# Attention and shared experts in one loop over 64 tiles of 128 tokens

**Profile.** One profiled execution on the slowest core, in us unless ns is written; L12 is line 12 of the kernel. 1 busy time (PEld: TensorE's weight loads), 2 busy tenths in 40 slices (PEclk: granted clock), 3 DMA queues, 4 the chain that ended last, 5 costly groups with the idle time before them and its releaser, 6 DMA issues.

```text
span 1436.0 us, 51817 instructions
## 1 busy us (share of the span) xinstructions
PE 1212.7 (84%) x20920; PEld 966.8 (67%) x20921; DVE 994.9 (69%) x2033; ACT 681.7 (47%) x1145; POOL 265.0 (18%) x252
## 2 busy tenths in 40 slices
PE   2587888787979898888888897989797997999996
PEld 1466667666757676667766675767576776788875
DVE  5865756766766766676776675767576776788885
ACT  2143535453535454545453544444444545666663
POOL 4010101000000010101010101010101017777775
PEclk9787989898989998989998999999898999999999
DMA  4111212121212121212121202021201044444442
GB/s 162 55 39 39 67 40 68 39 69 39 69 39 68 40 69 39 69 39 69 40 68 39 69 32 68 32 68 32 68 18 61 3 96 126 124 138 143 143 134 59
DMA packets 74994, 96.23 MB, mean 67 GB/s; under 512 B 19708, under 2 KB 58912, under 8 KB 74788
## 3 DMA queue, kind: packets, MB, share of 16 engines
q1 hardware_dynamic: 62388, 63.57, 13.9%
q0 software_dynamic: 12400, 29.42, 6.9%
HBM read 58.76 MB, written 36.29 MB: 66 GB/s over the span
## 4 chain that ended last, share of the span: by engine, by line
PE 71%; issue 15%; DVE 5%; DMA 5%; POOL 2%; SPq 1%; ACT 0%; another core or an unknown queue 0%; POOLq 0%; ACTq 0%; DVEq 0%
PE bank L548 9%; PE bank L549 8%; PE bank L550 8%; PE bank L501 6%; PE bank L515 6%; PE bank L573 5%; PE bank L487 4%; PE bank L575 4%; PE bank L574 4%; PE bank L703 4%; PE bank L716 2%; PE bank L598 2%; DMA out_rows<-sb_arena,sb_idx 2%; DMA sb_idx<-slot_table 2%; PE bank L529 1%
## 5 line engine op out<-in xcount | busy, mean ns | idle before, releaser
L383 POOL DMA_INDIRECT slot_table<-sb_tokid,sb_slot x64 | 63.0, 984 | 1066.1 <-DVE sb_slot L1137 989.0
L802 ACT ACTIVATE sb_hid_hi<-sb_arena 128x512 fp32r<-128x512 f32 x128 | 80.9, 632 | 225.5 <-PE bank L575 211.5
L1072 DVE TENSOR_TENSOR sb_arena<-bank,sb_silu 128x512 f32<-128x512 f32 x128 | 88.3, 690 | 112.8 <-PE bank L550 110.2
L501 PE MATMUL bank<-sb_arena 32*16 32x32 f32 x8192 | 97.4, 196 | 68.5 <-issue 57.5
L501 PEld LDWEIGHTS bank<-sb_arena 32*16 32x16 f32 x8192 | 82.4, 94 | 99.2 <-issue 97.9
L762 ACT ACTIVATE sb_arena<-sb_arena 128x512 f32<-128x512 f32 x64 | 40.4, 631 | 224.6 <-DVE sb_arena L1020 218.6
L1077 DVE TENSOR_TENSOR sb_hid_lo<-sb_arena,sb_hid_hi 128x512 fp32r<-128x512 f32 x128 | 86.0, 672 | 79.7 <-ACT sb_hid_hi L802 79.6
L515 PEld LDWEIGHTS bank<-sb_arena 32*16 32x16 f32 x8192 | 78.9, 92 | 66.5 <-issue 66.0
L515 PE MATMUL bank<-sb_arena 32*16 32x32 f32 x8192 | 90.2, 194 | 38.1 <-issue 37.2
L797 ACT ACTIVATE sb_silu<-bank 128x512 f32<-128x512 f32 x128 | 76.5, 598 | 96.7 <-PE bank L550 80.8
L548 PE MATMUL bank<-sb_y_hi,sb_gate_hi 128*128 128x512 f32 x256 | 119.8, 468 | 0.2 <-DVE sb_y_lo L1064 0.2
(11 more groups left out here) (155 smaller groups left out, 2785.2 us busy)
## 6 DMA issues: line engine op xcount, KB each, us to landing
sb_arena<-in_xT SPq DMA_DIRECT2D x16, 512.0 KB, 3.4
sb_base<-in_x SPq DMA_DIRECT2D x16, 512.0 KB, 4.1
routed_rows<-sb_ys SPq DMA_DIRECT2D x16, 512.0 KB, 5.1
y_rows<-sb_ys SPq DMA_DIRECT2D x16, 512.0 KB, 6.4
routed_rows<-sb_base SPq DMA_DIRECT2D x16, 512.0 KB, 3.0
sb_e_gu<-in_gate_up SPq DMA_DIRECT2D x15, 512.0 KB, 4.5
sb_e_down<-in_down SPq DMA_DIRECT2D x16, 256.0 KB, 5.6
sb_demod_b<-demod_rows SPq DMA_DIRECT2D x15, 256.0 KB, 4.9
```

What stands on the lines that cost most here:

```text
L501: last = mm(ps_s[32 * q:32 * q + HEADS, 32 * pr:32 * pr + 32], keysum[32 * q:32 * q + 32, HEADS * pr:HEADS * (pr + 1)], keyT[32 * q:32 * q ...
L1072: v.tensor_tensor(hid[:, :], ps_up[:, :], silu[:, :], ALU.mult).then_inc(sem("hid_ready"), 1)
```

**Old kernel.**

| | before |
|---|---|
| median of 3 runs | 1433.19 us (1429.46 to 1442.18) |
| span of the profiled execution | 1436.0 us |
| TensorE busy | 1212.7 us (84%) |
| VectorE busy | 994.9 us (69%) |
| ScalarE busy | 681.7 us (47%) |
| GpSimd busy | 265.0 us (18%) |
| chain that ended last, TensorE | 71% |
| chain that ended last, "issue" | 15% |

**Computes.**

```python
def modulated_linear(x, s, aff_w, aff_b, w, b):
    style = s @ aff_w.T + aff_b
    w_mod = w[None] * style[:, None, :]
    demod = rsqrt(sum(w_mod * w_mod, axis=2) + EPS)
    return einsum('bni,boi->bno', x, w_mod * demod[:, :, None]) + b

kx = modulated_linear(x, s, k_aff_w, k_aff_b, k_w, k_b).reshape(B, N, 16, 16)   # q = k = v
A = softmax(einsum('bnhd,bnjd->bnhj', kx, kx) / 4)            # each token, among its 16 heads
mix = einsum('bnhj,bnjd->bnhd', A, kx).reshape(B, N, 256)
out = modulated_linear(mix, s, o_aff_w, o_aff_b, o_w, o_b)
top = top_1(out @ router_w.T)                                 # one expert, sigmoid of its logit
routed = (up * silu(gate)) @ down[expert]                     # input scaled by that score
shared = (silu(out @ sh_gate.T) * (out @ sh_up.T)) @ sh_down.T
result = x + shared + routed
```

**Modification.** Each engine now has a `period` per tile of 128 tokens: the shared experts of tile `i`, the second half of the attention of tile `i + 1` and the first half of that of tile `i + 2`. The shared products hold the tokens as the stationary side and stream the weights, 256 gate and 256 up columns at once in four groups `g`; the hidden rows are turned on TensorE before the down product, whose sum comes out as rows. The output projection is one float32 product instead of three. All expert weights are loaded within the loop, base and ys have two buffers of a batch each, and the token numbers are advanced right behind each chunk's choice. The routed loop keeps its work. The core of the diff:

```diff
-            def product(bk, hi, lo, j, f):
-                for k in range(KT):
-                    if j == 0 and f is not None:
-                        wait(pe, "y_lo_ready", KT * f + k + 1)
-                    mm(bk[:, :], hi[:, j, k, :], y_hi[:, k, :], start=(k == 0), stop=False)
-                    mm(bk[:, :], hi[:, j, k, :], y_lo[:, k, :], start=False, stop=False)
-                    last = mm(bk[:, :], lo[:, j, k, :], y_hi[:, k, :], start=False, stop=(k == KT - 1))
-                return last
...
-                    for k in range(KT):
-                        mm(bk[:, :], wo_hi[:, k, cols], aT_hi[:, k, :], start=(k == 0), stop=False)
-                        mm(bk[:, :], wo_hi[:, k, cols], aT_lo[:, k, :], start=False, stop=False)
-                        last = mm(bk[:, :], wo_lo[:, k, cols], aT_hi[:, k, :], start=False, stop=(k == KT - 1))
...
                     for k in range(KT):
...
+                        last = mm(ps_t[:, cols], wo[:, k, cols], aT[:, k, :], start=(k == 0), stop=(k == KT - 1))
...
+            def shared_in(i, par, g):
+                if g == 0:
+                    wait(pe, "y_lo_ready", i + 1)
+                wait(pe, "hid_ready", G * i + g - 1)
+                for k in range(KT):
+                    for n, (a, w) in enumerate(((y_hi, gu_hi_w), (y_hi, gu_lo_w), (y_lo, gu_hi_w))):
+                        last = mm(ps_gu[g % 2][:, :], a[:, par, k, :], w[:, k, g, :],
+                                  start=(k == 0 and n == 0), stop=(k == KT - 1 and n == 2))
+                last.then_inc(sem("gu_done"), 1)
+            def shared_turn(i, g):
+                wait(pe, "hid_ready", G * i + g + 1)
+                wait(pe, "hid_lo_ready", G * i + g)
+                for j in range(JG):
+                    last = nc.tensor.transpose(ps_h[:, j * P:(j + 1) * P], hid[:, g % 2, j * P:(j + 1) * P], ident)
+                last.then_inc(sem("hT_done"), 1)
+            def shared_out(i, g):
+                wait(pe, "hid_lo_ready", G * i + g + 1)
+                if g == 0:
+                    wait(pe, "base_ready", i)
+                for j in range(JG):
+                    for n, (a, w) in enumerate(((hid_hi, down_hi), (hid_hi, down_lo), (hid_lo, down_hi))):
+                        last = mm(ps_acc[:, 0:F], a[:, g % 2, j, :], w[:, JG * g + j, :],
+                                  start=(g == 0 and j == 0 and n == 0), stop=(g == G - 1 and j == JG - 1 and n == 2))
+                last.then_inc(sem("down_done"), 1)
+            def period(i, par, b, now=True, after=True, attend_on=True, project_on=True, rank_of=None):
+                n, m = i + 1, i + 2
+                if now:
+                    shared_in(i, par, 0)
+                if after:
+                    shared_turn(i - 1, G - 1)
+                if project_on:
+                    project(m, b + 1, par)
+                if attend_on:
+                    attend(n)
+                if after:
+                    shared_out(i - 1, G - 2)
+                if now:
+                    shared_in(i, par, 1)
+                    shared_turn(i, 0)
+                if attend_on:
+                    turn(n)
+                if after:
+                    shared_out(i - 1, G - 1)
+                if rank_of is not None:
+                    route_rank(rank_of)
+                if now:
+                    shared_in(i, par, 2)
+                    shared_turn(i, 1)
+                if attend_on:
+                    out_linear(n)
+                if project_on:
+                    gram(m)
+                if now:
+                    shared_out(i, 0)
+                if attend_on:
+                    route_in(n, project_on)
+                if now:
+                    shared_in(i, par, 3)
+                    shared_turn(i, 2)
+                    shared_out(i, 1)
 
...
+            with pe.Fori(1, NCHUNK - 1) as c:
+                with pe.Fori(CB * c, CB * c + CB) as b:
+                    for par in range(BT):
+                        period(BT * b + par, par, b)
+                route_rank(c)
...
+            def period(c, p, now=True, after=True, attend_on=True, project_on=True):
+                i = TILES * c + p
+                n, m = i + 1, i + 2
+                nb, npar, nt = CB * c + (p + 1) // BT, (p + 1) % BT, (p + 1) % TILES
+                if now:
+                    silus(i, 0)
+                if after:
+                    hid_high(i - 1, G - 1)
+                if now:
+                    silus(i, 1)
+                    hid_high(i, 0)
+                if attend_on:
+                    aT_copy(n, nb, (p + 1) // BT % CB, npar)
+                if now:
+                    silus(i, 2)
+                    hid_high(i, 1)
+                if attend_on:
+                    yT_copy(n, (p + 1) // BT % CB)
+                    y_high(n, npar)
+                if project_on:
+                    exps(m)
+                if attend_on:
+                    score_exp(n, nt)
+                if now:
+                    silus(i, 3)
+                if attend_on:
+                    ys_copy(n, nb, (p + 1) // BT % CB, npar, nt)
+                if now:
+                    hid_high(i, 2)
...
+            def period(c, p, now=True, after=True, attend_on=True, project_on=True, next_on=True):
+                i = TILES * c + p
+                n, m = i + 1, i + 2
+                npar, nt = (p + 1) % BT, (p + 1) % TILES
+                lb, lbpar = CB * c + (p + TILES - 1) // BT - CB, (p + TILES - 1) // BT % CB
+                if after:
+                    hidden(i - 1, G - 1)
+                    hid_low(i - 1, G - 2)
+                if p == 0 and after:
+                    place(c - 1)
+                if now:
+                    hidden(i, 0)
+                if after:
+                    hid_low(i - 1, G - 1)
+                if p == TILES - 1 and now:
+                    choose(c)
+                    if not (isinstance(c, int) and c == 0):
+                        next_ids(c)
+                if attend_on:
+                    normalise(n)
+                if project_on:
+                    keys(m)
+                if now:
+                    hidden(i, 1)
+                    hid_low(i, 0)
+                if project_on:
+                    values(m)
+                if not attend_on and now:
+                    place(c)
+                    list_tiles(1)
+                if after:
+                    sum_rows(i - 1, lb, lbpar, (p + 1) % BT)
+                if now:
+                    hidden(i, 2)
+                    hid_low(i, 1)
+                if not attend_on and now:
+                    list_tiles(2)
+                if next_on and p % BT == 1:
+                    modulate(CB * c + (p + BT + 1) // BT, (p + BT + 1) // BT % CB)
+                if project_on:
+                    soft(m)
+                if attend_on:
+                    y_low(n, npar)
+                    highest(n, nt)
+                if project_on:
+                    soft_turn(m)
+                if attend_on:
+                    score_of(n, nt)
...
+            def next_ids(f):
+                wait(dve, "slots_out", 16 * TILES * f)
+                wait(dve, "tokid_ready", f)
+                v.tensor_scalar(tokid[:, :], tokid[:, :], float(CHUNK), None, ALU.add)\
+                    .then_inc(sem("tokid_ready"), 1)
...
-                if not first_chunk:
...
-                    wait(dve, "slots_out", 16 * TILES * f)
-                    wait(dve, "tokid_ready", f)
-                    v.tensor_scalar(tokid[:, :], tokid[:, :], float(CHUNK), None, ALU.add)\
-                        .then_inc(sem("tokid_ready"), 1)
```

More of the change, by code:

```diff
@@ L20 @@
 KT = F // P
+NT = TOKENS // P
+BT = SEQ // P
 CHUNK = 512
@@ L27 @@
 JT = SF // P
+G = SF // F
+JG = JT // G
 NMOD = 6
@@ L34 @@
 EMPTY = TOKENS
[L35 to L38, removed]
+EXPERTS_IN = 16 * 2 * EXPERTS
 EPS = 1e-8
@@ L153, in build_program @@
         zT = sb("zT", [P, 32])
[L154 to L164, removed]
+        rz = sb("rz", [P, HEADS])
+        yT = sb("yT", [P, KT, P])
+        y_hi = sb("y_hi", [P, 2, KT, P], F32R)
+        y_lo = sb("y_lo", [P, 2, KT, P], F32R)
+        silu = sb("silu", [P, 2, F])
+        hid = sb("hid", [P, 2, F])
+        hid_hi_base = -(-nc.sbuf_base // 32) * 32
+        hid_hi = sb("hid_hi", [P, 2, JG, P], F32R)
+        hid_lo = sb("hid_lo", [P, 2, JG, P], F32R)
+        base = sb("base", [P, 2, BT, F])
+        ys = sb("ys", [P, 2, BT, F])
         top = sb("top", [P, TILES])
@@ L275, in load_slots, with load_demod @@
                 sp.dma_start(idx[:, u:u + 1], slot_table[bass.ds(at, P), :]).then_inc(sem(f"idx_in{u}"), 16)
[L277 to L285, removed]
+            def load_demod(b):
+                wait(sp, "wkb_ready", b)
+                sp.dma_start(demod_b, demod_rows[bass.ds(b, 1), :].partition_broadcast(P))\
+                    .then_inc(sem("demod_in"), 16)
@@ new lines, in load_xt, with load_base, store_base @@
```

(220 more changed lines are left out.)

575 lines of the change are left out of this document (172 added, 403 removed).

**Predicted.** TensorE and the way its work is fed were taken to bound the kernel. A start of 63 us, 64 tiles at 16.4 us (1,050) and 251 us behind them gave 1,364; predicted 1,365 us, range 1,285 to 1,450.

**Effect.** Faster: a run takes 2.8% less time than it did.

| | before | after |
|---|---|---|
| median | 1431.33 us (1429.44 to 1442.18, 4 runs) | 1395.97 us (1393.1 to 1405.57, 4 runs) |
| ratio to before | | 0.972, 95% interval 0.964 to 0.980 |
| span of the profiled execution | 1436.0 us | 1394.4 us |
| first shared product starts | 83.0 us | 47.9 us |
| last shared product starts | 1187.4 us | 1138.4 us |

The change is faster by 2.8% by this ratio, by 2.5% by the quotient of the medians. In the two traces 41.6 us went: 35.1 before the first shared product, 13.9 between the first and the last and 1.5 in the routed loop; 8.9 came back between the last shared and the first routed product. These stretches do not hold the same work in both: the attention of two and a half tiles, which stood ahead of the first shared product, now lies behind it.

The account below looks back on a forecast made before the run.

Parts of the forecast that it names:

- spacing the batches of small attention products: In the tile loop: wide products around each batch, some now 3 us apart, cut the loss per tile from 4.4 to 2.1 us.
- The loss per tile: TensorE's tile loop: 2.1 us instead of 4.4, about 1.2 for a waiting turn, 0.9 for issue and half rate.
- The work: TensorE's products and turns in one tile of the loop, estimated at 14.3 us against 13.4 before the change.
- the 64 tiles: The whole tile loop: 16.4 us per tile, 1,050 us in all.
- The turn behind the exponential: In each tile, the turn that waits for the fourth hidden group behind the exponential: about 1.2 us lost.
- The start: Ahead of the loop: first shared product at 63 us, after two tiles of attention instead of four.
- The part behind the shared experts: After the shared experts end, at about 1,185 us before the change: the remaining 251 us of the span stay.
- The feared 18.5 us per tile: Tile loop: VectorE's order, the score chain and issue gaps give about 1,500 us; slower by over 1% had chance 0.19.

**Why the prediction was right in its direction and wrong in its reason.**

- **The main cause of the outcome: TensorE's loop body of two tiles is not read again on each pass.** The kernel before has a body of one chunk, four tiles, and its instruction queue moved 3.11 MB in 190 packets; the changed kernel moved 0.51 MB in 31. Between 200 and 1,050 us it moved 142 packets before and none after. With TensorE's body alone written out for four tiles, in the same order, the queue moved 192 packets in all and the kernel took 1507.1 us instead of 1396.0, 5.2% more than before the change. So the short body is worth 111 us, and the rest of the change costs about 76: without the short body it would have been a loss. TensorE's work per tile, added up from rows of the trace before, is 14.3 us against 13.4 before; by this estimate some 58 of the 76 us are added work, which no run tests.
- **The step that failed: that the gain would come from spacing the batches of small attention products.** The prediction read the idle time of the kind "issue" as batches standing too close. It did not account for the 190 packets, nor that the gaps behind the ranking product (39.9 us in 14 times) and at the loop's head (15.9 in 13) came at the same instruction of nearly every chunk. The written-out body has the new spacing and is slower: its 1507.1 us lie above the forecast's range of 1,285 to 1,450. So that the measured time fell into the range is luck: it hangs on the short body, which no term of the sum carried. In the trace before, 2,486 TensorE records (products and weight loads) fall into 70 us, and a chunk, one pass of the body, takes 71.0; after, 2,689 fall into 4.1 to 4.2 tiles, so some 1,300 are a pass of two tiles. The Trainium skill, "Runtime: NRT & Kernel Launch", section "Instruction fetch mechanics", gives TensorE room for 2,048 instructions, refilled in blocks of 16 KiB, and says that a taken branch to a target outside the current window of two pages must fetch first. The traces agree with the room: some 1,300 per pass stay, some 2,500 are read again, in packets of 16.4 KB. They do not bear out a window of two 16 KiB blocks: at the page's 256 instructions per block 1,300 are about five blocks, by estimate, and the jump back fetched none.
- **The loss per tile was put at 2.1 us for every tile; it is 0.9 in three of four and about 7 in the fourth.** The work was estimated well: 14.3 us, and the undisturbed tile takes 15.2 to 15.3. But GpSimd's scatter of token numbers, 512 single writes of 4 bytes per chunk, holds TensorE or VectorE up in nearly every chunk. With the scatters left out all tiles of the steady loop take 15.2 to 15.4 us and the kernel 1308.3 us; with the scatters issued and not written it took 1311.3 in one run. So the 64 tiles came to 1090.5 us, 17.0 each, where 1,050 was said. The kernel before pays for its scatters too: without them it takes 1332.9 us. That part of the gain is a smaller price of the scatters in the changed kernel (5.8% of the time of before against 7.6%, 6.5 us a chunk against 7.6) is possible, but near the edge of the intervals and not shown.
- **The turn behind the exponential was mis-sized.** TensorE's turn of hidden rows that waits for the last hidden group was given 1.2 us per tile; TensorE waits at these turns 25.1 us in 63 times, 0.4 each.
- **The start was mis-sized the other way.** The first shared product was put at 63 us; it starts at 47.9, against 83.0 before, since the attention of one and a half tiles stands ahead of it and not of four. It waits last for the low part of the weights from GpSimd, 5.9 us.
- **The part behind the shared experts was said to stay at 251 us and takes 256.0.** It took 248.6 before: the last shared product stood at 1187.4 us, 30 and not 27 behind the last ranking product. The routed loop is as long as before (238.8 against 240.3), but 17.2 us now lie between the last shared and the first routed product, against 8.3. The list of routed tiles is ready only as the shared experts end, so the loads that hang on it stand in a row: the first of them begins 2.4 us behind the last shared product, and before the change it began 9.4 us ahead of it. The chain of waits after, start us and us:

```profile
1139.62 0.20 DVE sb_woff L1128
...
1147.20 1.98 DMA sb_idx<-slot_table
...
1150.44 3.54 DMA sb_arena<-y_rows,sb_idx
...
1154.02 0.70 PE bank L627 x2
```

- **The sum of the misses:** -15 at the start, +40 in the tiles, +5 behind them, 30 us above the forecast of 1,365. The feared 18.5 us per tile, by the chain from one tile's scores to the next and by VectorE's order, did not come: in an undisturbed tile the chain fits into 15.3 us. VectorE's share of the chain of waits, 5% before, is now 31%, so the next gain may have to serve both engines.

**What to carry to other kernels.**

When the page shows an instruction queue with megabytes, or idle time of the kind "issue" at the same instruction of every pass, a loop body may be read anew: count the engine's records per pass and try a shorter body with the same order before moving work. When one pass of several is long at varying places, look at what another engine sent out some ten microseconds earlier; leaving it out, moving it and keeping the requests without their writes told cause from neighbour here. And a gap on TensorE can cost twice, once as itself and once in the half rate behind it.

**What the runs showed of the hardware.**

- A chunk's 512 indirect writes of 4 bytes to memory held up engines at instructions that neither wait for them nor touch their data. On TensorE there were gaps of up to 5.0 us within a batch, most of them beginning 8 to 13 us after the first scatter did. VectorE stood five times, 35.0 us in all and up to 8.3, at the maximum of the scores, on a wait whose releaser the profile does not know; with the scatters left out, or their writes dropped, no such wait stands in the trace. In one of these chunks TensorE had ended the scores and gone on while VectorE stood for 7.5 us:

```profile
748.74 0.69 DVE L975 TENSOR_REDUCE sb_rowmax<-bank 128x32 f32<-128x512 f32 x1 [7.50 <-remote]
```

  They cost 88 us, 6% of the changed kernel. The instruction queue moved no packet between 200 and 1,050 us there, so it is not the reading of code. By what way a write reaches an engine's issue was not settled; it was not tried with other sizes of write or another target.
- After a gap of 2.3 us the products ran at 0.43 us each instead of 0.23, for the next 5 to 6 us. The granted clock was 0.50 from 616 to 621 us, the lower of its two levels (1.2 GHz), and 1.00 from 622 to 627 us (2.4 GHz); in the stretch of 70 us around it the mean was 0.95.
